# Attention and quantized FFN on eight cores: two more residual-row slots, restarted bank pairs, row traffic issued by SyncE

**Profiler page.** The page is one execution under the profiler, slowest core; times in us unless marked ns, Lnnn a source line. Parts: engine busy times, 40 slices in busy tenths (PEclk is TensorE's granted clock), DMA queues, the critical chain, the costliest instruction groups (busy, mean ns, idle before and its releaser), DMA issues.

```text
span 1717.6 us, 29185 instructions; the slowest of 8 cores (1702.5 to 1717.6 us)
## 1 busy us (share of the span) xinstructions
PE 1592.6 (93%) x8816; PEld 769.6 (45%) x8816; DVE 996.5 (58%) x1817; ACT 819.2 (48%) x1405; POOL 630.5 (37%) x748
## 2 busy tenths in 40 slices
PE   5999999999999989999979999899987999889996
PEld 2454455555554434444434444344443444434443
DVE  1775534446776756677756348464383554834656
ACT  4571304535553534434566446355453554544554
POOL 0000000005776777778604333235313343143341
PEclk9999999999999999999989999999998999989998
DMA  8581300215775786777773000600024000520004
GB/s 246 190 267 50 97 1 14 92 35 173 223 222 169 218 237 178 213 223 222 236 231 123 1 1 27 219 1 1 1 91 155 1 1 1 163 83 1 1 26 172
DMA packets 71670, 197.75 MB, mean 115 GB/s; under 512 B 15072, under 2 KB 15456, under 8 KB 71520
## 3 DMA queue, kind: packets, MB, share of 16 engines
q1 hardware_dynamic: 35808, 98.17, 17.9%
q0 software_dynamic: 31104, 80.94, 16.1%
q10 hardware_dynamic: 4608, 16.78, 3.0%
HBM read 142.46 MB, written 54.53 MB: 115 GB/s over the span
## 4 chain that ended last, share of the span: by engine, by line
PE 64%; DVE 11%; DMA 10%; issue 7%; POOL 3%; ACT 3%; DVEq 1%; SPq 0%; ACTq 0%; POOLq 0%
PE PQf L756 11%; PE AV L699 7%; PE PQf L779 6%; PE AV L628 6%; PE AV L756 5%; PE PQf L663 5%; PE AV L663 4%; DMA sct<-scT 4%; PE AV L779 3%; DMA xtB<-x2s 3%; PE AV L654 2%; PE AV L738 2%; PE PQf L654 2%; POOL tw L497 2%; DVE xr L1024 2%
## 5 line engine op out<-in xcount | busy, mean ns | idle before, releaser
L699 PE MATMUL AV<-RK,ptr 128*128 128x512 bf16 x1056 | 256.0, 384 | 2.0 <-ACT xr L1218 1.9
L452 POOL DMA_DIRECT2D qwt<-qwT x96 | 57.9, 603 | 398.5 <-PE AV L699 398.4
L1210 ACT COPY ptr<-PT 128x512 bf16<-128x512 bf16 (+3 forms) x144 | 78.7, 546 | 248.4 <-PE PT L688 248.3
L524 POOL TENSOR_TENSOR gTA<-yA 128x512 bf16<-128x512 f32 x96 | 100.2, 1047 | 239.4 <-ACT yA L1183 239.3
L524 POOL TENSOR_TENSOR gTB<-xr 128x512 bf16<-128x512 f32 x96 | 121.7, 1278 | 94.1 <-DVE xr L1015 94.1
L699 PEld LDWEIGHTS AV<-RK,ptr 128*128 128x128 bf16 x1056 | 98.4, 99 | 97.2 <-issue 7.7
L497 POOL TENSOR_TENSOR tw<-tw,sct 128x512 f32<-128x512 f32 x96 | 125.6, 1308 | 42.8 <-DMA sct<-scT 35.8
L756 PE MATMUL PQf<-hTbA,RK 128*128 128x512 bf16 x512 | 128.9, 400 | 7.1 <-ACT hTfB L1276 3.6
L663 PE MATMUL PQf<-RK,qT 128*128 128x512 bf16 (+2 forms) x528 | 122.7, 375 | 6.4 <-DVE qT L910 5.7
L1015 DVE TENSOR_SCALAR xr<-PQf,b1c 128x512 f32<-128x512 f32 x64 | 47.5, 742 | 131.0 <-PE PQf L756 131.0
L756 PE MATMUL PQf<-hTbB,RK 128*128 128x512 bf16 x512 | 120.9, 379 | 0.0
(11 more groups left out here) (194 smaller groups left out, 3088.0 us busy)
## 6 DMA issues: line engine op xcount, KB each, us to landing
qwt<-qwT POOLq DMA_DIRECT2D x96, 256.0 KB, 4.5
sct<-scT POOLq DMA_DIRECT2D x96, 256.0 KB, 5.4
xr<-x ACTq DMA_DIRECT2D x32, 512.0 KB, 4.7
xr<-x SPq DMA_DIRECT2D x32, 512.0 KB, 5.9
x2s<-xr SPq DMA_DIRECT2D x32, 512.0 KB, 4.4
wfs<-wst POOLq DMA_DIRECT2D x48, 256.0 KB, 4.6
RK<-wfs SPq DMA_DIRECT2D x6, 2048.0 KB, 16.0
h0s<-x2nT SPq DMA_DIRECT2D x32, 256.0 KB, 5.1
```

The lines of the kernel that those rows point to most:

```text
L524: g.tensor_tensor(out=sl(gT[e], m, 512), in0=ya, in1=ya, op=ALU.mult).then_inc(g_sq, 1)
L699: mm = t.matmul(AV1[:, h * 512:(h + 1) * 512], lhsT=ptr[:, (k % 2) * 512 + b * 128:(k % 2) * 512 + (b + 1) * 128], rhs=val(c, b, h), start ...
L1210: a.copy(out=ptr[:, (k % 2) * 512:(k % 2) * 512 + w * 128], in_=PT[y % 2][:, 0:w * 128]).then_inc(a_pt, 1)
```

**Starting point.**

| what | value |
| --- | --- |
| time, median of 3 runs | 1720.01 us (1718.18 to 1720.15) |
| the profiled execution: span of the slowest core | 1717.6 us |
| spans of the 8 cores | 1702.5 to 1717.6 us |
| TensorE busy | 93% of the span |
| VectorE, ScalarE, GpSimd busy | 58%, 48%, 37% |
| 16 matmuls 128x512 of L756 at 1090.92 us | 3.62 us |
| granted TensorE clock, 1284 to 1294 us and 1313 to 1320 us | 1.00 and 0.66 |
| DMA rate, 1284 to 1294 us | 279 GB/s |
| x2s<-xr stores, issued by SyncE: median to landing | 4.4 us |
| out<-hTfB stores, issued by GpSimd: median to landing | 6.8 us |
| last row of all: its scale ready, its store issued | 1705.98, 1710.45 us |

**Computes.**

```python
x = x + ln(attn(ln(x), Wq, Wk, Wv, Wo))       # causal, scores * 1024 ** -0.5
x = x + ln(ffn(ln(x)))                        # ln without gain, over the last axis

def ffn(h):                                   # three blocks, six quantized linears with LoRA
    for blk in range(3):
        i0, i1 = 2 * blk, 2 * blk + 1
        y = qlora_linear(h, q[i0], scale[i0], bias[i0], la[i0], lb[i0])
        y = gelu(ln(y, gamma[blk], beta[blk]))
        y = qlora_linear(y, q[i1], scale[i1], bias[i1], la[i1], lb[i1])
        h = y + h
    return h
```

**Patch.** Two slots `xtD` are made on memory that only attention and weight unpacking use (`lab`, `tw2`, `qS`, `maskn`, `rsum`, `mx`). The six slots are given out by `row_home`; rows 0 and 1 of the first set are loaded earlier in the group. The bank of a row is `FP[f % 8 % 3]`, so that each group begins with AV1. All stores of rows move from GpSimd to SyncE, in one order with the loads. Two waits of the next group's first copies (`take`) move from the first to the fifth chunk.

```diff
+        lab, tw2, qS, maskn, rsum, mx, xtD = views([...attention only...], [("xtD", 2048, F32)])
+        def row_bank(f):
+            return FP[f % 8 % 3]
+        def row_home(g, e, t):
+            if e == 0 and t < 2:
+                return sl(xtD, t, 1024), d_xd[t], 16 * (2 * g + 1)
+            if e == 0:
+                return sl(xtA, t - 2, 1024), d_xa[t - 2], 16 * (g + 1)
+            if t < 2:
+                return sl(xtB, t, 1024), d_xb[t], 16 * (g + 1)
+            return sl(xtD, t - 2, 1024), d_xd[t - 2], 16 * (2 * g + 2)
 # SyncE
-                    if t < 2:
-                        q.wait_ge(a_g, c1(g, 2, e) + 8)
-                    else:
-                        q.wait_ge(v_o, row_done(g, e, t - 2))
+                def store_out(g, e, t):
+                    q.wait_ge(v_o, row_done(g, e, t))
+                    q.dma_start(out=out_h[row0:row0 + 128, :],
+                                in_=sl(hTf[e], t, 1024)).then_inc(d_out[e][t % 2], 16)
                 for g in range(NP):
-                    load_x2(g, 0, 0)
-                    load_x2(g, 0, 1)
+                    q.wait_ge(a_g, c1(g, 1, 0) + 8)
+                    for t in range(2):
+                        if g:
+                            q.wait_ge(v_o, row_done(g - 1, 1, t + 2))
+                        load_x2(g, 0, t)
+                    q.wait_ge(a_g, c1(g, 2, 0) + 8)
+                    load_x2(g, 0, 2)
+                    load_x2(g, 0, 3)
+                    q.wait_ge(a_g, c1(g, 2, 1) + 8)
                     load_x2(g, 1, 0)
                     load_x2(g, 1, 1)
                     if g + 1 < NP:
                         load_h(g + 1, 0)
-                    load_x2(g, 0, 2)
-                    load_x2(g, 0, 3)
-                    load_x2(g, 1, 2)
-                    if g + 1 < NP:
-                        load_h(g + 1, 1)
-                    load_x2(g, 1, 3)
+                    for e, t in ROWS:
+                        store_out(g, e, t)
+                        if (e, t) in ((0, 0), (0, 1)):
+                            load_x2(g, 1, t + 2)
+                        if (e, t) == (1, 1) and g + 1 < NP:
+                            load_h(g + 1, 1)
 # GpSimd: all of store_out and its waits removed
-                            if m < 2 and b == 0 and gg:
-                                g.wait_ge(v_o, row_done(gg - 1, 1, 2 + m))
-                                store_out(gg - 1, 1, 2 + m)
 # TensorE, lin1
-                            t.wait_ge(a_fo, cf(g, 0, 0) - (cf(g, 0, 0) - 3) % 3)
+                            t.wait_ge(a_fo, cf(g - 1, 1, 1) + 1)
 # TensorE, last
-                        if f >= 3:
+                        if f % 8 >= 3:
                             t.wait_ge(a_fo, f - 2)
+                        elif g:
+                            t.wait_ge(a_fo, f - 4 if f % 8 == 2 else f - 1)
                         ...
-                        if f % 3 == 2:
+                        if f % 8 % 3 == 2:
                             t.wait_ge(v_y, s1(g, 2) + 8)
 # VectorE, take (ScalarE likewise, with row_done(g - 1, 0, 3) in both places)
+                    if b == 0 and m == 4 and g:
+                        v.wait_ge(v_o, row_done(g - 1, 1, 1))
                     if b == 0 and m == 0:
                         if g:
                             v.wait_ge(p_f, cf(g - 1, 1, 3) + 1)
-                            v.wait_ge(v_o, row_done(g - 1, 1, 3))
```

More of the change, by code:

```diff
@@ L201, in build @@
         d_hb = [sem("d_hb%d" % i) for i in range(2)]
-        d_xt = [[sem("d_xt%d%d" % (e, i)) for i in range(2)] for e in range(2)]
+        d_xa, d_xb, d_xd = ([sem("d_x%s%d" % (n, i)) for i in range(2)] for n in ("a", "b", "d"))
         d_out = [[sem("d_out%d%d" % (e, i)) for i in range(2)] for e in range(2)]
@@ L222, in build @@
         ident = EO(nc.sbuf_tensor("ident", [128, 128], BF16))
-        maskn = EO(nc.sbuf_tensor("maskn", [128, 128], BF16))
         onesm = EO(nc.sbuf_tensor("onesm", [128, 128], BF16))
@@ L246, in build @@
         nmf = EO(nc.sbuf_tensor("nmf", [128, 4], F32))
-        mx = EO(nc.sbuf_tensor("mx", [128, 2 * NJ], F32))
         nmx = EO(nc.sbuf_tensor("nmx", [128, NT], F32))
-        rsum = EO(nc.sbuf_tensor("rsum", [128, 8 * NJ], F32))
         def views(*specs):
@@ L279, in build @@
                                    [("x2nT", 2048, BF16)])
-        lab = EO(nc.sbuf_tensor("lab", [128, 1536], BF16))
+        lab, tw2, qS, maskn, rsum, mx, xtD = views(
+            [("lab", 1536, BF16), ("tw2", 512, F32), ("qS", 1024, BF16), ("maskn", 128, BF16),
+             ("rsum", 8 * NJ, F32), ("mx", 2 * NJ, F32)],
+            [("xtD", 2048, F32)])
         wbf = (wst0, wst1)
-        tw2 = EO(nc.sbuf_tensor("tw2", [128, 512], F32))
         TW = (tw0, tw1, tw2)
-        qS = EO(nc.sbuf_tensor("qS", [128, 1024], BF16))
         W = [RK[NG - 2 - l] for l in range(NL)]
         WVT, WOB, WQT, WKT = RK[4], RK[5], RK[6], RK[7]
-        hTf, hTb, yS, gT, loS, xt, rstd = ((hTfA, hTfB), (hTbA, hTbB), (yA, yB), (gTA, gTB), (loA, loB),
-                                           (xtA, xtB), (rsA, rsB))
+        hTf, hTb, yS, gT, loS, rstd = ((hTfA, hTfB), (hTbA, hTbB), (yA, yB), (gTA, gTB), (loA, loB),
+                                       (rsA, rsB))
         PQf = EO(nc.psum_tensor("PQf", [128, 1024], F32))
@@ L426, in load_x2 @@
                     row0 = ORD[2 * g + e] * 512 + t * 128
-                    if t < 2:
-                        q.wait_ge(a_g, c1(g, 2, e) + 8)
-                    else:
-                        q.wait_ge(v_o, row_done(g, e, t - 2))
-                    q.dma_start(out=sl(xt[e], t % 2, 1024), in_=x2s[row0:row0 + 128, :]).then_inc(d_xt[e][t % 2], 16)
-                for g in range(NP):
-                    load_x2(g, 0, 0)
-                    load_x2(g, 0, 1)
+                    home, landed, _ = row_home(g, e, t)
+                    q.dma_start(out=home, in_=x2s[row0:row0 + 128, :]).then_inc(landed, 16)
+                def store_out(g, e, t):
+                    row0 = ORD[2 * g + e] * 512 + t * 128
+                    q.wait_ge(v_o, row_done(g, e, t))
+                    q.dma_start(out=out_h[row0:row0 + 128, :],
+                                in_=sl(hTf[e], t, 1024)).then_inc(d_out[e][t % 2], 16)
+                for g in range(NP):
+                    q.wait_ge(a_g, c1(g, 1, 0) + 8)
[7 more added lines that the diff above has]
+                    q.wait_ge(a_g, c1(g, 2, 1) + 8)
                     load_x2(g, 1, 0)
@@ L439, in _ @@
                         load_h(g + 1, 0)
-                    load_x2(g, 0, 2)
-                    load_x2(g, 0, 3)
-                    load_x2(g, 1, 2)
-                    if g + 1 < NP:
-                        load_h(g + 1, 1)
-                    load_x2(g, 1, 3)
+                    for e, t in ROWS:
[4 more added lines that the diff above has]
+                            load_h(g + 1, 1)
+                for e in range(2):
+                    for i in range(2):
+                        q.wait_ge(d_out[e][i], 16 * 2 * NP)
             @block.gpsimd
@@ L528, in round_h @@
                     g.tensor_copy(out=hb(0, m), in_=t4(sl(hTf[0], m, 512))).then_inc(g_hb, 1)
[L530 to L533, removed]
                 for gg in range(NP):
@@ L546, in _ @@
                                 round_h(gg, b, m)
[L547 to L555, removed]
             @block.tensor
@@ L793, in last @@
                             t.wait_ge(a_raw, NT)
-                        if f % 3 == 2:
+                        if f % 8 % 3 == 2:
                             t.wait_ge(v_y, s1(g, 2) + 8)
                         for h in range(2):
-                            bank = FP[f % 3][:, h * 512:(h + 1) * 512]
+                            bank = row_bank(f)[:, h * 512:(h + 1) * 512]
                             for j in range(NJ):
@@ L806, in last @@
                             for o in range(4 * h, 4 * h + 4):
-                                dst = FP[f % 3][:, o * 128:(o + 1) * 128]
+                                dst = row_bank(f)[:, o * 128:(o + 1) * 128]
                                 t.matmul(dst, lhsT=hTb[e][:, ss * 1024 + o * 128:ss * 1024 + (o + 1) * 128],
@@ L1047, in row_stats @@
                     k = f % 4
-                    bank = FP[f % 3]
+                    bank = row_bank(f)
                     v.wait_ge(p_f, f + 1)
@@ L1062, in row_out @@
                     v.wait_ge(a_rs3, f + 1)
-                    v.wait_ge(d_xt[e][t % 2], 16 * (2 * g + t // 2 + 1))
-                    v.scalar_tensor_tensor(out=row, in0=row, scalar=col(rs1, f), in1=sl(xt[e], t % 2, 1024),
+                    home, landed, n = row_home(g, e, t)
+                    v.wait_ge(landed, n)
+                    v.scalar_tensor_tensor(out=row, in0=row, scalar=col(rs1, f), in1=home,
                                            op0=ALU.mult, op1=ALU.add).then_inc(v_o, 1)
@@ L1175, in take @@
                     a.wait_ge(p_l1, c1(g, b, 0) + m + 1)
```

(5 more changed lines are left out.)

**After the run.** New time over old: 0.9777, so faster.

| | before | after |
| --- | --- | --- |
| time | 1718.18 to 1720.15 us | 1679.49 and 1679.69 us |
| ratio after / before | | 0.9777, 95% interval 0.9756 to 0.9798 |
| span of the slowest core in the profiled execution | 1717.6 us | 1678.1 us |
| spans of the 8 cores | 1702.5 to 1717.6 us | 1666.4 to 1678.1 us |

The change saves about 40 us.

A forecast was written before the change was run, and what follows sets the result against it. TensorE was taken to stand still at three group boundaries for one late residual row. Savings 17.5 + 1.8 + 8 + 4.5 + 5 = 36.8 us gave 1683 us, 1685 after allowance; range 1678 to 1697.

The forecast's parts named there:

- The stall waits: TensorE's waits for the third square at the three group boundaries, 5.36, 7.37 and 4.80 us: claimed to go, saving 17.5 us.
- waits of about 2 us: TensorE's waits at the start of each group, 1.58 us in the second boundary: claimed to stay.
- The clock: Matmuls after the boundary pauses run at half clock: full clock returned put at 2, 3 and 4 us, discounted to 8.
- The bank restart: Each group starts on a free bank: second group's 6.29 us wait yields 4.5 us, third boundary's 3.62 us wait yields 1.8.
- The tail: Kernel end, last row and last store: 5 us saved by a shorter load wait and a store landing sooner.
- The late load: At the kernel's end the last row waits 3.15 us for its load; 2.6 us of that claimed to go.
- The last store: At the kernel's end, a store issued by SyncE rather than GpSimd claimed to land about 2.4 us sooner.
- Allowing for some of it turning up again: Whole kernel: some savings may return as other waits, so 1685 us was forecast instead of 1683.
- The way to be slower: Second activation load queues behind six stores; at 27 us, TensorE stalls 13 us per boundary, about 1724 us; slower: chance 0.03.

**Why the prediction was right.**

The forecast was 1685 us, in a range of 1678 to 1697: a sum of 36.8 us, less 1.8 for savings that might turn up again as other waits. The change measured 1679.6 us, a ratio of 0.9777 (0.9756 to 0.9798), about 40 us. The forecast was worked out from rows of the slowest core. There the three periods (from the first residual row of one group to that of the next) fell by 33.6 us, where the forecast's terms make 31.8, and the tail behind the last such row by 6.8 us, where it had 5.

**Main cause.** Before, SyncE loaded the last residual row of each group into a slot that came free only two rows earlier. VectorE idled for it (10.37 us at the second boundary), GpSimd waited for VectorE with that row's store, and behind the store stood the third of the next group's squares, which GpSimd forms for the variance and without which TensorE couldn't go on. GpSimd in the kernel before, second boundary of the slowest core:

```profile
1301.34 1.05 POOL L524 TENSOR_TENSOR gTA<-yA 128x512 bf16<-128x512 f32 x1
1310.62 0.60 POOL L532 DMA_DIRECT2D out<-hTfB  x1 [8.23 <-DVE hTfB L1064]
1311.24 3.04 POOL L524 TENSOR_TENSOR gTA<-yA 128x512 bf16<-128x512 f32 x3
```

TensorE stood 5.36, 7.37 and 4.80 us there and then ran its matmuls at half clock for some microseconds. Undoing both halves of the cure, the slots and the place of the stores, brought back 24.4 of the 30.0 us that the change took out of the periods (means of the 8 cores), with the store waiting up to 8.7 us for its row again. That shows the cause.

**The stall waits, 17.5 us, were forecast to go, and went.** At the boundaries of the changed kernel one wait of 1.4 to 1.6 us before the first square is left, as forecast (waits of about 2 us were to stay).

**The forecast named six slots and stores off GpSimd together as the cure** and said nothing on their shares. With the stores put back on GpSimd alone the periods did not change at all (578.8 against 579.0 us). With the four slots put back alone they grew by 4.7 us. So either part removes the long stall, since it takes a late row and a store that waits for it; the slots also remove small delays of earlier rows, which I had not priced.

**The clock, 8 us.** It can't be told apart from the waits exactly. From the first residual row to the end, TensorE, with the same number of matmuls, was busy 578.5 us before and 570.0 after, means of the 8 cores (581.9 and 571.3 on the slowest). That makes 8.5 us, or 10.6 on the slowest core, so the size was right. Before, from 1312.4 to 1317.7 us, behind the wait of 7.37 us, the granted clock was 0.50 and eight matmuls of 128x512 took 3.62 us. In the changed kernel, from 1290.0 to 1295.3 us, it was 1.00 and eight took 1.89 us. By the Trainium skill, "TensorE: Matmul & The Clock Gate", the section on the HAM clock gate, these are the two levels of 1.2 and 2.4 GHz; the trace agrees, with matmuls of 512 columns that start 0.43 us apart at the lower level and 0.22 us at the upper.

**The bank restart, 4.5 us in the second group and 1.8 us at the third boundary, plus its share of the clock.** With the old rotation put back alone the first period grew by 4.6 us and the third by 3.7 us, 8.5 us in all: right. But it's worth that only while nothing later sets the time. As the only part left of the change it saved 5.6 us in the periods of the traced execution, as the freed wait at the third boundary was taken up by the stall, and no measurable time (ratio 1.0006, 0.9994 to 1.0018).

**The tail, 5 us forecast, 7.6 measured (mean of the cores).** This is the term that was mis-sized, and mainly by the store. The late load was put at 2.6 us. With four slots put back alone the tail grew by 3.2 us, of which the last row's own wait makes 2.3 and an earlier row's the rest. The last store was to land 2.4 us sooner, from the medians to landing of 6.8 and 4.4 us. Putting the stores back on GpSimd alone costs 4.1 us, and little of that is landing. These are the last stores, issued by SyncE in the changed kernel and by GpSimd with the stores put back (slowest core of each, us to landing):

```profile
out<-hTfB SPq DMA_DIRECT2D x1, 512.0 KB, 2.8
```

```profile
out<-hTfB POOLq DMA_DIRECT2D x1, 512.0 KB, 3.5
```

On the mean of the cores SyncE issued 0.5 us sooner behind the row, and the store landed 0.5 us sooner behind its issue (2.98 against 3.46 us). The other 3.2 us come behind the landing: the core's span ends 0.29 us after it where SyncE issues and awaits the stores, and 3.47 us after it where GpSimd does. So this term was right in its direction only: the store landed 1 us sooner and not 2.4, and the larger part was a cost that was not in the sum. The wait for the landings moved with the stores, and which of the two makes the 3.2 us was not tried. The Trainium skill, "DMA: Bandwidth & Descriptors", Specifications, gives a first-byte latency of about 1 us for DMAs issued by GpSimd and 0.6 for SyncE. An estimate by these figures alone is 0.4 us, near the 0.5 us of the landing here and far from the 4.1 us of the whole.

**"Allowing for some of it turning up again", minus 1.8 us.** Nothing turned up again on the slowest core, where periods and tail fell by 40.4 us against the 36.8 of the sum; all periods fell to the same 193 us on all cores.

**The way to be slower, a second activation load that comes late behind six stores, 1724 us.** It didn't happen. The load's median to landing fell from 12.5 to 8.7 us, and TensorE passed from the first to the second set without a wait. Two of the four residual loads that used to run at the boundary now land earlier in the group.

**What to carry to other kernels.**

When an engine issues DMAs in program order between its arithmetic, look at what each DMA waits for: the wait holds all that stands behind it. Such a stall has two ends, the late data and the waiting issue in front of critical work, and undoing either may be enough; try the parts alone before paying for both, and don't add up their single worths. A wait taken away ahead of another one that ends at a fixed time may be worth nothing in the measured time until the later one is gone too. For a comparison finer than the spread between cores, measure the period of a repeating stage on every core: in the changed kernel it is the same within 0.5 us on all of them. And time the end of a kernel by itself: of what the last store cost here, most lay behind its landing.

**What the runs showed of the hardware.**

Moving the stores and the final wait for them from GpSimd to SyncE shortened the stretch from the start of the last row's arithmetic to the end from 8.8 to 4.65 us. From the landing of the last 512 KB store to the end of the core's span it took 3.47 us with GpSimd and 0.29 us with SyncE, on each of the 8 cores.

The length of a wait alone did not decide whether TensorE fell to half clock. In the six traces, from 1076 us on, matmuls at half clock followed all 54 waits above 4 us, 21 of 23 waits of 3 to 4 us, 10 of 25 of 2.1 to 3 us, 58 of 135 of about 2.0 us, and none of 152 between 1.25 and 1.9 us. This is one of the two long ones without, in the kernel before, core 7:

```profile
1305.59 0.38 PE L738 MATMUL AV<-gTA,onesm 128*128 128x512 bf16 x1 [3.73 <-POOL gTA L524]
1305.80 1.89 PE L756 MATMUL PQf<-hTbA,RK 128*128 128x512 bf16 x8
```

And a wait of 2.00 us before the last GELU chunk was followed by half clock at 1246.43 us in the changed kernel, as this row of TensorE's timeline, some 0.9 us behind that wait, shows (eight take 1.89 us at full clock):

```profile
1247.33 3.19 PE L810 MATMUL AV<-RK,gTA 128*128 128x512 bf16 x7
```
